# One of five product streams of a convolution split into three float32r products

## The edit

The stream of minus one is no longer multiplied in float32. ScalarE copies it to a float32r tile (`high`), VectorE subtracts that from the stream (`low`, also float32r), and the weight blocks of this stream are split once in the same way (`w_high`, `w_low`). TensorE forms the product as w_high x high + w_low x high + w_high x low, three blocks each, into the same bank. The other four streams stay as they are. The low part of lane 0 stands in VectorE's order between the second intermediate and the middle streams of lane 1; that of lane 1 between the two last differences. The high part of lane 0 stands in ScalarE's order behind the positive part of lane 0 and one part of the normalising, that of lane 1 behind the taking of lane 0's stream of one. What is left of that normalising is issued image by image.

```diff
+        high = per_lane(lambda n: sb(n, [C, S], f32r), "high")
+        low = per_lane(lambda n: sb(n, [C, S], f32r), "low")
+        w_high = sb("w_high", [C, BLOCKS, C], f32r)
+        w_low = sb("w_low", [C, BLOCKS, C], f32r)
...
+            def minus_products(weights, stream, images, start=False, stop=False):
+                for t in range(BLOCKS):
+                    last = products(by_image(minus_ps[:, 0:S])[:, images, 0:U], weights[:, t, :],
+                                    by_image(stream)[:, images, t:t + U],
+                                    start and t == 0, stop and t == BLOCKS - 1)
+                return last
...
-                blocks_of(minus_ps, 2, middle[lane][:, 1, :], slice(lo, hi), 0, U).then_inc(minus_done[lane], 1)
+                pe.wait_ge(high_ready[lane], step + 1)
+                minus_products(w_high, high[lane], slice(lo, hi), start=True)
+                minus_products(w_low, high[lane], slice(lo, hi))
+                pe.wait_ge(low_ready[lane], step + 1)
+                minus_products(w_high, low[lane], slice(lo, hi), stop=True).then_inc(minus_done[lane], 1)
...
+            def high_part(lane, step):
+                _, _, lo, hi = work(lane, step)
+                at = slice(K * lo, K * hi)
+                act.wait_ge(middle_ready[lane], step + 1)
+                if step:
+                    act.wait_ge(minus_done[lane], step)
+                nc.scalar.activation(high[lane][:, at], middle[lane][:, 1, at], ACT.Copy).then_inc(high_ready[lane], 1)
...
-                        late.append((c, k + 1, split, end))
+                        late += [(c, k + 1, b, b + 1) for b in range(split, end)]
...
+                high_part(1, step)
                 for c in CHAINS:
                     at = before_next_group(c, step)
...
                 positive_part(0, step)
-                for part in late:
+                for part in late[:1]:
+                    normalise(*part)
+                if step + 1 < STEPS:
+                    high_part(0, step + 1)
+                for part in late[1:]:
                     normalise(*part)
...
+            def low_part(lane, step):
+                _, _, lo, hi = work(lane, step)
+                at = slice(K * lo, K * hi)
+                dve.wait_ge(high_ready[lane], step + 1)
+                nc.vector.tensor_tensor(low[lane][:, at], middle[lane][:, 1, at], high[lane][:, at].bitcast(f32),
+                                        ALU.subtract).then_inc(low_ready[lane], 1)
...
+                if lane and step != LEAD:
+                    low_part(0, step)
                 dve.wait_ge(f_ready[lane], step + 1)
...
+                nc.vector.tensor_copy(w_high[:, :, :], w[:, 2, :, :]).then_inc(weights_step, 1)
+                dve.wait_ge(weights_step, 7)
+                nc.vector.tensor_tensor(w_low[:, :, :], w[:, 2, :, :], w_high[:, :, :].bitcast(f32),
+                                        ALU.subtract).then_inc(weights_step, 1)
...
                 last_difference(0, step)
+                low_part(1, step)
                 last_difference(1, step)
```

More of the change, by code:

```diff
@@ L7, in conv_scan_kernel @@
     f32 = mybir.dt.float32
+    f32r = mybir.dt.float32r
     ALU = mybir.AluOpType
@@ L194, in conv_scan_kernel @@
         middle_ready = per_lane(sem, "middle_ready")
+        high_ready = per_lane(sem, "high_ready")
+        low_ready = per_lane(sem, "low_ready")
         e2_ready = per_lane(sem, "e2_ready")
@@ L289, in conv_scan_kernel @@
         SUM_STEPS = 3
-        WEIGHT_STEPS = 6
+        WEIGHT_STEPS = 8
         @block.sync
@@ L628, in _ @@
             halves_1 = [2 * b + half for b in summed(1, 0) for half in range(2)]
+            high_part(0, 0)
             for j in halves_1[0:2]:
@@ L631, in _ @@
             take_one(0, 0)
+            high_part(1, 0)
             take_one(1, 0)
@@ L634, in _ @@
             positive_part(0, 0)
+            high_part(0, 1)
             positive_part(1, 0)
@@ L637, in _ @@
             take_one(0, 1)
+            high_part(1, 1)
             take_one(1, 1)
@@ L641, in _ @@
             positive_part(0, 1)
+            high_part(0, 2)
             positive_part(1, 1)
@@ L853, in make_weights @@
                 nc.vector.tensor_scalar(w[:, 1, :, :], w[:, 1, :, :], 0.5, None, ALU.mult)
-                nc.vector.tensor_scalar(w[:, 2, :, :], w[:, 2, :, :], 1.0 / 6.0, None, ALU.mult)
-                nc.vector.tensor_scalar(w[:, 3, :, :], w[:, 3, :, :], -1.0 / 6.0, None,
-                                        ALU.mult).then_inc(weights_step, 1)
+                nc.vector.tensor_scalar(w[:, 2, :, :], w[:, 2, :, :], 1.0 / 6.0, None, ALU.mult).then_inc(weights_step, 1)
+                nc.vector.tensor_scalar(w[:, 3, :, :], w[:, 3, :, :], -1.0 / 6.0, None, ALU.mult)
+                dve.wait_ge(weights_step, 6)
+                nc.vector.tensor_copy(w_high[:, :, :], w[:, 2, :, :]).then_inc(weights_step, 1)
+                dve.wait_ge(weights_step, 7)
+                nc.vector.tensor_tensor(w_low[:, :, :], w[:, 2, :, :], w_high[:, :, :].bitcast(f32),
+                                        ALU.subtract).then_inc(weights_step, 1)
             def put_together(c, images):
@@ L926, in _ @@
             row_begins(0, LEAD)
+            low_part(0, LEAD)
             for half in range(2):
```

## The program it belongs to

```python
def step(carry, x_row):
    inp = x_row + carry
    out = jax.nn.relu(conv_row(inp) + bias[None, :, None])   # 128 -> 128 channels, 9 taps
    return (out, out)
_, outs = jax.lax.scan(step, jnp.zeros_like(x_rows[0]), x_rows)
...
x = x + _L0_conv_ref(_gn(x), L0_conv_kernel, L0_conv_bias)
```

## The kernel as it stood

| | |
|---|---|
| measured time, median of 3 | 2072.28 us (2072.09 to 2073.17) |
| the profiled execution's own time | 2073.1 us |
| its span | 2071.3 us |
| TensorE matmul busy | 1989.3 us (96%), 8806 records |
| TensorE weight load busy | 1649.9 us (80%) |
| VectorE busy | 1857.4 us (90%) |
| ScalarE busy | 1600.6 us (77%) |
| GpSimd busy | 546.5 us (26%) |
| granted TensorE clock | 0.985 of full speed |
| chain that ended last | TensorE 93%, VectorE 3% |

### One profiled run, no edit

How to read it: one execution, slowest core, us unless ns; L and a number is a source line. 1 busy time by engine, 2 the same in 40 slices (tenths; PEclk the granted TensorE clock), 3 DMA queues, 4 the chain that set the end, 5 groups by cost and what they waited for, 6 DMA issues and landing times.

```text
span 2071.3 us, 28135 instructions
## 1 busy us (share of the span) xinstructions
PE 1989.3 (96%) x8806; PEld 1649.9 (80%) x8806; DVE 1857.4 (90%) x3452; ACT 1600.6 (77%) x2904; POOL 546.5 (26%) x299
## 2 busy tenths in 40 slices
PE   1589999999999999999999999999999999999998
PEld 0478888888888888888888888888888888888886
DVE  7789999999999999999999999999999999999997
ACT  6778999898888978887788889888656665666553
POOL 0012222222222222222222222222222222222222
PEclk7789999999999999999999999999999999999999
DMA  9946664667556535665466555566323423342322
GB/s 393 345 141 191 191 214 145 213 195 246 155 184 203 185 120 185 205 200 173 152 212 191 187 161 156 188 190 214 102 96 124 163 96 111 127 144 96 120 96 72
DMA packets 218547, 356.30 MB, mean 172 GB/s; under 512 B 5280, under 2 KB 201888, under 8 KB 218400
## 3 DMA queue, kind: packets, MB, share of 16 engines
q1 hardware_dynamic: 218400, 354.51, 52.0%
HBM read 236.52 MB, written 117.96 MB: 171 GB/s over the span
## 4 chain that ended last, share of the span: by engine, by line
PE 93%; DVE 3%; issue 1%; ACT 1%; DMA 1%; DVEq 0%; POOLq 0%; POOL 0%; SPq 0%; ACTq 0%
PE y_ps L402 55%; PE one_ps L402 19%; PE minus_ps L402 19%; DVE bn L692 1%; DMA xr<-in_x 1%; ACT unused L565 0%; ACT xn L517 0%; ACT unused L574 0%; DVE xn L675 0%; DVE z L795 0%; DVE e L805 0%; DVE z L675 0%; DVE y_ps L781 0%; DVE xn L868 0%; DVE part L767 0%
## 5 line engine op out<-in xcount | busy, mean ns | idle before, releaser
L392 POOL TENSOR_TENSOR xr<-positive,xr 128x800 f32<-128x800 f32 (+1 forms) x292 | 545.0, 1866 | 1518.6 <-DVE middle L811 1175.0
L402 PE MATMUL y_ps<-ends,w 128*128 128x264 f32 (+1 forms) x3504 | 798.7, 383 | 2.2 <-DVE ends L825 2.2
L517 ACT ACTIVATE xn<-xr,norm 128x102 f32<-128x102 f32 x1514 | 773.5, 585 | 3.4 <-DVE norm L754 3.4
L402 PEld LDWEIGHTS y_ps<-ends,w 128*128 128x128 f32 x3504 | 654.4, 189 | 122.6 <-issue 3.1
L402 PE MATMUL y_ps<-e,w 128*128 128x272 f32 (+1 forms) x1752 | 446.3, 391 | 14.5 <-issue 7.0
L402 PE MATMUL one_ps<-middle,w 128*128 128x272 f32 (+1 forms) x1752 | 447.5, 391 | 4.1 <-ACT plus_one L529 4.1
L402 PE MATMUL minus_ps<-middle,w 128*128 128x272 f32 (+1 forms) x1752 | 444.9, 390 | 2.8 <-DVE part L767 2.8
L402 PEld LDWEIGHTS y_ps<-e,w 128*128 128x128 f32 x1752 | 328.3, 190 | 85.7 <-DVE e L805 10.6
L795 DVE SCALAR_TENSOR_TENSOR z<-y_ps,xn 128x864 f32<-128x864 f32 (+1 forms) x284 | 296.6, 1044 | 107.3 <-PE y_ps L402 103.4
L542 ACT ACTIVATE positive<-y_ps 128x272 f32<-128x272 f32 (+1 forms) x292 | 155.7, 533 | 303.5 <-DVE z L795 287.9
L402 PEld LDWEIGHTS one_ps<-middle,w 128*128 128x128 f32 x1752 | 329.3, 190 | 75.1 <-issue 4.5
(11 more groups left out here) (65 smaller groups left out, 700.2 us busy)
## 6 DMA issues: line engine op xcount, KB each, us to landing
xr<-in_x SPq DMA_DIRECT2D x96, 1200.0 KB, 8.8
out<-xr SPq DMA_DIRECT2D x96, 1200.0 KB, 6.5
stat_in<-in_x SPq DMA_DIRECT2D x116, 900.0 KB, 5.6
xr<-in_x SPq DMA_DIRECT2D x12, 900.0 KB, 11.6
xr<-in_taps SPq DMA_DIRECT2D x1, 576.0 KB, 15.2
bias_col<-in_bias SPq DMA_DIRECT2D x1, 0.5 KB, 15.7
```

The source lines that it names most:

```text
L392: nc.gpsimd.tensor_tensor(x_row(c, n, lo, hi), positive[lane][:, lo:hi, :], x_row(c, n, lo, hi), ALU.add).then_inc(row_final[lane], 1)
L402: return nc.tensor.matmul(bank, weight, moving, start=start, stop=stop, skip_group_check=True)
L517: last = nc.scalar.activation(rows_n, rows, ACT.Identity, scale=norm[c][:, g % 2, 0, b:b + 1], bias=norm[c][:, g % 2, 1, b:b + 1])
```

## A guess before measuring

TensorE was taken to bound the kernel at 13.60 us per step, VectorE's loop close behind at 13.3 us. The loop's growth to 13.9 us (about 40 us) plus 5 to 20 us from ScalarE led to 2125 us, range 2090 to 2185 us.

## Measured

Change in run time: +4.2%.

The changed kernel takes 2159.41 us (median of 4 runs, 2158.72 to 2160.55), the kernel before in the same runs 2072.33 us: a ratio of 1.0418 (95% interval 1.0402 to 1.0433), 87 us slower. The forecast of 2125 us was on the right side and too small by 34 us; the range of 2090 to 2185 us holds the time.

The account below looks back on a forecast made before the run.

Parts of the forecast that it names:

- a loop close behind: VectorE's loop from input row through end streams and TensorE to the next input row: 13.3 us against TensorE's 13.60 us.
- the way to the end of the first end stream: First part of VectorE's loop, from its input row to the end of the first lane's end stream: about 10.15 us.
- TensorE sheds 0.7 us per step: Nine one-pass products at 0.115 us replace six records of 1.37 us per lane, saving 0.34 us per lane.
- The loop grows to 13.9 us: VectorE's loop: 13.3 us plus 0.74 for two subtractions less 0.1 hidden in a wait, 0.3 us over today's step.
- the two terms behind them: After the end streams: 0.1 us handover to TensorE, then 3.04 us from its start on them to the next input row.
- this term: Longer VectorE loop: 144 steps, each 0.3 us over today's step, give about 40 us.
- ScalarE adds 5 to 20 us through TensorE's first products: Two ScalarE copies of about 0.45 us per step make a positive part late, delaying TensorE's first products: 5 to 20 us.
- the normalising from 1210.95 on: Row cited for ScalarE having no room in a heavy step: normalising ends when the next positive part starts at 1213.98.
- this second copy, whose wait for the middle streams the prediction named: ScalarE's second copy, about 0.45 us, said to hold ScalarE until the second lane's middle streams are there.
- Slower, not faster: Whole kernel: slower by over 0.2% at chance 0.83, within 0.2% 0.05, faster by over 0.2% 0.12.
- The way to the other side: Hidden slack in VectorE's loop absorbs its additions; keeping half of TensorE's 0.7 us per step gives about 2025 us.

Follow-up runs that it names:

- the products alone: Changed kernel with high and low tiles filled once before the first step, so no ScalarE copies or VectorE subtractions, nine float32r products kept: 2035.56 us, ratio 0.9816.
- the streams alone: Changed kernel with copies, subtractions and waits kept, but the products of minus one are the earlier kernel's three float32 ones: 2162.77 us, ratio 1.0432.

## Looking back

### Why the kernel got slower, and what the prediction had right and wrong

**The main cause.** The kernel takes 2159.4 us instead of 2072.3 us because preparing the two float32r parts lengthens the loop that runs from a row's input over its end streams (those of 0 and infinity) and TensorE's products of them to the next input row. The larger share is that of VectorE's two subtractions, which stand in this loop ahead of the end streams: with ScalarE's copies taken out and the subtractions left in place the kernel took 2134.0 us, 62 of the 87 us. With the same subtractions moved behind the outputs of the second lane, where VectorE had been waiting for TensorE, it took 2053.6 us: 80 us for the place alone (that kernel used the low parts of the step before, so it measures the place and is no working variant). The smaller share, 25 us on top, is that of ScalarE's copies, which make the stream of one late, and VectorE waits for that stream inside the same loop. With the subtractions and copies in and plain float32 products it took 2162.8 us, so the new products have no share in the loss.

**TensorE bounds the kernel before, with a loop close behind: right.** Before, TensorE had no break in a step of 13.60 us. The prediction put the loop at 13.3 us. (One of its terms, the way to the end of the first end stream, is given as 10.15 us; its rows add up to 9.40 + 0.71 = 10.11 us, and the loop to 13.25 us.) With the nine products and none of the preparation the step fell to 13.34 us and the kernel to 2035.6 us, and there the loop and TensorE were about equally long: the first end stream was done 0.19 us before TensorE began on it, the distance seen where TensorE waits for it. So 0.26 us of the step could be gained, where 0.3 was forecast.

**TensorE sheds 0.7 us per step: more than twice too much.** The prediction took a float32r product for half of a float32 record, 0.115 us. Measured, the weight loads of such products are 0.133 us apart, and nine products took 1.18 us in one lane and 1.25 us in the other in place of 1.37 us, 0.31 us less in a step. The step fell by 0.26 us. The Trainium skill, FP8 and Floating Point Precision, section TensorE Precision Notes, states that true float32 takes four passes through the array, and that there is also a reduced-precision way of reading float32. The trace agrees that a float32 product costs far more than a float32r one, but at 0.457 us (1.37 / 3) against 0.133 us the ratio is 3.4, not 4. Nine products for three leave little of it. This miss did not enter the forecast's sum, as the saving was expected to be lost to a wait in any case.

**The loop grows to 13.9 us: the mechanism right, the size a little short.** The prediction has two subtractions of 0.37 us in the loop, of which 0.1 us hides in a wait. A light step, in which ScalarE is not late, takes about 14.05 us, and the subtractions did what was forecast: 10.03 us from the input row to the end streams against 9.40 us, 0.63 us more where the prediction had 0.64. What was short were the two terms behind them: from the end of the first end stream to TensorE's start it was 0.19 us (1272.67 to 1272.86), not 0.1, and from there to the next input row 3.12 us (1272.86 to 1275.98), not 3.04. In place of 40 us this term was 62 us (2134.0 - 2072.3); 0.15 us in each of 144 steps is 22 us.

**ScalarE adds 5 to 20 us through TensorE's first products: size too small, and the path wrong.** The prediction expected a late positive part to hold TensorE. In the changed kernel, from 100 to 2000 us, no wait of TensorE in the step's products is put down to ScalarE. The copies did add 25 us on top of the subtractions (2159.4 - 2134.0), by way of the stream of one (its product, which ScalarE takes out of PSUM), which VectorE needs for its outputs: the copy of lane 0 stands ahead of four normalising instructions, the positive part of lane 1 and that stream. In a step with six normalising instructions between the positive parts VectorE waited 0.49 us for it; most such steps took 14.26 us, against 14.05 us for a light one. That ScalarE had no room is right for this place (with the products alone its stream of one was done 0.04 us before VectorE used it), but the row that the prediction gave for it, the normalising from 1210.95 on, stands ahead of lane 0's positive part, in a light step, and the copy stands behind it.

**What was not forecast: the copies alone would have lost the gain as well.** With the copies and no subtractions the kernel took 2098.0 us, 62 us over the products alone (2035.6 us) and 26 us over the kernel before; with lane 1's copy only, 2044.8 us. So this second copy, whose wait for the middle streams the prediction named, costs 9 us by itself, and lane 0's costs the rest. The loss can't be split into two fixed shares: the copies are worth 62 us alone and 25 us beside the subtractions, the subtractions 98 us alone (2134.0 - 2035.6) and 61 us beside the copies (2159.4 - 2098.0), and together they are 124 us (2159.4 - 2035.6). Up to VectorE's first outputs they lie side by side, one delaying VectorE, the other what VectorE waits for, and there the later one counts. From the input row to these outputs it was 6.66 us with neither, 6.99 us in a step with lane 0's subtraction and ScalarE in time, 7.20 us with the copies alone, and 7.27 us in a heavy step with both; the sum of both delays would have given 7.53 us. The Trainium skill, TensorE: Matmul & The Clock Gate, section Architectural detail: the array is 16× 32×32, not 1× 128×128, says that ScalarE and VectorE work through their queues in strict order; the trace agrees, as ScalarE's copy of 0.44 us made all behind it late although none of it needs the copy.

**Slower, not faster: right.** The way to the other side was slack in the loop that would take in the additions. There was hardly any inside it: the two subtractions moved the end streams by 0.63 us. The slack was behind the outputs of the second lane, where VectorE waited for TensorE; moved there, the subtractions cost 18 us (2053.6 - 2035.6) instead of 98.

### What to carry to other kernels

When the bounding engine is busy all the time, look for the loop that is nearly as long: what a change takes from the engine is worth at most the distance between the two (here 13.60 to 13.34 us), and what it puts into the loop costs nearly its full time (here 0.63 of 0.74 us). Where an instruction stands in an in-order engine decides more than how long it takes; the same two subtractions cost 98 us in the loop and 18 us behind it. For this kernel splitting one operand in two could bring 37 us at most (2072.3 - 2035.6), and only with both the subtractions and the copies off the paths to the next row. No run here shows a working kernel that does this: TensorE needs both parts in the same step.

### What the runs showed of the hardware

A float32r product of 128x128 by 272 columns costs 0.131 to 0.139 us in a full queue (nine in 1.18 and 1.25 us; in the second a short wait for the end stream may be included), while a float32 product of the same shape takes 0.457 us. The granted clock was 1.00, which is the upper level of 2.4 GHz, in the windows from 500 to 1500 us. Three kernels differ in how long it takes from the start of the end products to the next input row, which uses the first lane's result. It was 3.04 us in the kernel before, where float32 products ran without a break ahead of them, 3.12 us with the products alone, where float32r products did, and 3.11 us with float32 products only and a wait ahead (1220.39 to 1223.50 in the kernel with the streams alone). Why is not shown. The rows of the last, TensorE and then VectorE:

```profile
1220.39 5.58 PE L411 MATMUL y_ps<-ends,w 128*128 128x264 f32 x24
```

```profile
1223.50 1.06 DVE L836 SCALAR_TENSOR_TENSOR z<-y_ps,xn 128x864 f32<-128x864 f32 x1 [0.66 <-PE y_ps L411]
```
